# Idle semaphore increments at nine places of TensorE's local program, and five separating increments removed

**Profile.** One profiled execution on the slowest core, in us unless ns is written; L12 is line 12 of the kernel. 1 busy time (PEld: TensorE's weight loads), 2 busy tenths in 40 slices (PEclk: granted clock), 3 DMA queues, 4 the chain that ended last, 5 costly groups with the idle time before them and its releaser, 6 DMA issues. The chain is left out here.

```text
span 1905.4 us, 78082 instructions
## 1 busy us (share of the span) xinstructions
PE 1794.2 (94%) x31832; PEld 1267.3 (67%) x31832; DVE 1403.8 (74%) x3018; ACT 1529.1 (80%) x3083; POOL 1526.5 (80%) x795
## 2 busy tenths in 40 slices
PE   7998548999999999999999999999999999999996
PEld 4666424676767767677766767676766767666765
DVE  3698545777777777777777777778777777777764
ACT  4467546888888888888888888889888888888873
POOL 2488779888988888888888888889887888888840
PEclk8999579999999999999999999999999999999998
DMA  2600000101012010113011030101021010210101
GB/s 90 193 1 1 1 22 22 45 25 45 22 43 82 25 43 25 45 30 92 25 27 40 26 100 23 44 25 43 25 80 45 23 45 25 58 31 25 45 25 44
DMA packets 50212, 79.90 MB, mean 42 GB/s; under 512 B 13212, under 2 KB 35534, under 8 KB 49102
## 3 DMA queue, kind: packets, MB, share of 16 engines
q1 hardware_dynamic: 49181, 73.95, 14.1%
q10 hardware_dynamic: 528, 1.05, 0.2%
q0 software_dynamic: 160, 0.00, 0.0%
HBM read 23.48 MB, written 3.57 MB: 14 GB/s over the span
## 5 line engine op out<-in xcount | busy, mean ns | idle before, releaser
L1221 POOL TENSOR_TENSOR rot<-raw,tab 128x1024 f32<-128x1024 f32 x192 | 453.1, 2360 | 191.5 <-DVE raw L1302 136.2
L1639 PE MATMUL ps_l<-wqkv,xT 128*128 128x512 f32 x1152 | 576.3, 603 | 8.9 <-ACT raw L1474 4.3
L1223 POOL TENSOR_TENSOR raw<-raw,tab 128x1024 f32<-128x1024 f32 x192 | 453.8, 2364 | 15.1
L1273 DVE TENSOR_REDUCE ps_l<-sq 128x8 f32<-128x512 f32 x384 | 263.2, 691 | 112.6 <-ACT sq L1468 111.9
L1468 ACT ACTIVATE sq<-ps_l 128x512 f32<-128x512 f32 x384 | 230.6, 601 | 48.3 <-PE ps_l L1639 44.4
L1656 PE MATMUL ps_l<-ident,rot 128*128 128x128 f32 x1536 | 240.0, 280 | 20.0 <-POOL rot L1229 15.8
L1639 PEld LDWEIGHTS ps_l<-wqkv,xT 128*128 128x128 f32 x1152 | 191.0, 192 | 98.8 <-issue 47.2
L1656 PEld LDWEIGHTS ps_l<-ident,rot 128*128 128x128 f32 x1536 | 177.9, 142 | 94.8 <-issue 58.8
L1474 ACT ACTIVATE raw<-ps_l 128x512 f32<-128x512 f32 x384 | 225.6, 601 | 15.5 <-POOL rot L1229 15.5
L1302 DVE TENSOR_TENSOR raw<-raw,ps_l 128x1024 f32<-128x1024 f32 x192 | 229.6, 1217 | 5.4
L1228 POOL TENSOR_TENSOR rot<-rot,raw 128x1024 f32<-128x1024 f32 x96 | 226.7, 2362 | 7.5
(11 more groups left out here) (218 smaller groups left out, 3451.7 us busy)
## 6 DMA issues: line engine op xcount, KB each, us to landing
vs<-v_l SPq DMA_DIRECT2D x48, 390.0 KB, 4.0
vs<-v_l SPq DMA_DIRECT2D x120, 130.0 KB, 3.3
vs<-v_l SPq DMA_DIRECT2D x48, 260.0 KB, 4.1
wqkv<-in_wqkv SPq DMA_DIRECT2D x6, 1536.0 KB, 7.8
lwo<-in_lwo SPq DMA_DIRECT2D x48, 64.0 KB
vw_flat<-vw_rows SPq DMA_DIRECT2D x4, 616.0 KB
vw<-vw_flat SPq DMA_DIRECT2D x4, 576.0 KB, 4.9
lw<-in_w SPq DMA_DIRECT2D x6, 341.0 KB
```

Of the source, the lines that this page charges most:

```text
L1221: pool.tensor_tensor(w, r, tab[:, u, 2 * k, t:t + 1, :].broadcast_to([P, HEADS, DH]), ALU.mult).then_inc(rot_step, 1)
L1223: pool.tensor_tensor(r, r, tab[:, u, 2 * k + 1, t:t + 1, :].broadcast_to([P, HEADS, DH]), ALU.mult).then_inc(rot_step, 1)
L1273: dve.tensor_reduce(n2[:, t, 8 * j:8 * j + 8], sq[:, i % NSQ, :].rearrange("p (h d) -> p h d", d=DH), X_AXIS, ALU.add).then_inc(n2_done, 1)
L1639: pe.matmul(ring("project", t, j), xT[:, b, c0:c0 + P], w, start=True, stop=True).then_inc(proj_made if j < 4 else values_projected[t], 1)
```

**Starting point.**

| what | value |
|---|---|
| time, median of 3 runs | 1908.2 us (1905.19 to 1910.45) |
| the profiled execution: its time, its span | 1907.27 us, 1905.4 us |
| TensorE matmuls busy | 1794.2 us, 94% of the span, 31832 records |
| TensorE weight loads | 1267.3 us, 67%, 31832 records |
| ScalarE, GpSimd, VectorE busy | 80%, 80%, 74% |
| mean granted TensorE clock | 0.973 |

**Computes.**

```python
def attn_layer(x, Wqkv, qs, ksc, Wo):
    qkv = x @ Wqkv                                   # 128 -> 3 * 1024
    q, k, v = jnp.split(qkv, 3, -1)                  # 16 heads of 64
    q = l2norm(q) * qs
    k = l2norm(k) * ksc
    q = q * cos * scale + rotate_half(q) * sin * scale
    k = k * cos * inv + rotate_half(k) * sin * inv
    out = local_attention(q, k, v)                   # windows of 32 rows, keys of this and the last window
    return out @ Wo

def ffn_layer(x, g, bln, W1, b1, W2, b2):
    xn = (x - mu) / jnp.sqrt(var + 1e-05) * g + bln
    a, gate = jnp.split(xn @ W1 + b1, 2, -1)         # 2 * 341
    return a * gelu(gate) @ W2 + b2

for i in range(6):
    x = attn_layer(shift_tokens(x), ...) + x
    x = ffn_layer(shift_tokens(x), ...) + x
```

**Modification.** Three things change, and no data passes another way:

- The five separating increments go. Of each half they were six on TensorE (two ahead of `score`, four ahead of `weigh`; 288 in all), four on ScalarE and one on VectorE. The waits ahead of them stay.
- A new semaphore `idle`, for which nothing waits, is incremented a number of times ahead of the product `project(1, 4)` of halves 5, 10, 15, 20, 25, 30, 35, 40 and 45: 96, 84, 96, 84, 92, 92, 96, 96 and 96 times, 832 in all.
- A second table for a place ahead of `project(0, 1)` holds only zeros and adds no instruction.

```diff
+        IDLE = {(0, 1): [0, 0, 0, ...
+                          0, 0, 0, 0, 0, 0, 0, 0, 0, 0, 0, 0, 0, 0, 0, 0, 0],
+                (1, 4): [0, 0, 0, 0, 0, 96, 0, 0, 0, 0, 84, 0, 0, 0, 0, 96, 0, 0, 0, 0, 84, 0, 0, 0, 0, 92, 0, 0, 0, 0, 92, 0, 0, 0, 0, 96, 0, 0, 0, 0, 96, 0, 0, 0, 0, 96, 0, 0]}
...
+        idle = sem("idle")
...
-        gate_begins, score_begins, weigh_begins, aggr_begins, affine_begins = (
-            sem(n) for n in ("gate_begins", "score_begins", "weigh_begins", "aggr_begins", "affine_begins"))
...
@@ statistics, VectorE
-                dve.sem_inc(aggr_begins, 1)
@@ take_normalised, ScalarE
-                act.sem_inc(affine_begins, 1)
@@ gates, ScalarE
-                act.sem_inc(gate_begins, 1)
@@ project, TensorE
                 h = half(l, b, u)
+                if (t, j) in IDLE:
+                    for _ in range(IDLE[t, j][h]):
+                        pe.sem_inc(idle, 1)
@@ score, TensorE
                     pe.wait_ge(masked, q + 2)
-                    pe.sem_inc(score_begins, 1)
@@ weigh, TensorE
                 later(pe, o_out, q)
-                pe.sem_inc(weigh_begins, 1)
```

More of the change, by code:

```diff
@@ L979, in local_layers @@
                   2, 2]
+        IDLE = {(0, 1): [0, 0, 0, 0, 0, 0, 0, 0, 0, 0, 0, 0, 0, 0, 0, 0, 0, 0, 0, 0, 0, 0, 0, 0, 0, 0, 0, 0, 0, 0, 0,
+                          0, 0, 0, 0, 0, 0, 0, 0, 0, 0, 0, 0, 0, 0, 0, 0, 0],
+                (1, 4): [0, 0, 0, 0, 0, 96, 0, 0, 0, 0, 84, 0, 0, 0, 0, 96, 0, 0, 0, 0, 84, 0, 0, 0, 0, 92, 0, 0, 0, 0, 92, 0, 0, 0, 0, 96, 0, 0, 0, 0, 96, 0, 0, 0, 0, 96, 0, 0]}
         def ring(*product):
```

**After the run.** Slower: a run takes 6.8% more time than it did.

The kernel became slower by 6.8%: 2038.3 us (2036.4 to 2040.2), ratio to the kernel before 1.068, 95% interval 1.0662 to 1.0699. The prediction said 1902 us, 1893 to 1914.

A forecast was written before the change was run, and what follows sets the result against it. The prediction took TensorE to set the time in the local layers and summed -10.5 us (borders), +5.2 us (idle increments) and -1 us (dropped increments) to -6.3 us: 1902 us, between 1893 and 1914.

The forecast's parts named there:

- the price of an idle increment: On TensorE at nine places: 832 idle increments at 6.2 ns each add 5.2 us, part of it hidden behind queued matmuls.
- The other side that the prediction named: TensorE: increments take 25 ns, 20.8 us idling against 10.5 us gained, kernel near 1918 us; chance of slower 0.20.
- the borders: TensorE's score groups, local layers: instructions arrive in pieces of some 250, whose borders cause 15.9 us of waits.
- The term of -10.5 us: TensorE's score groups, local layers: moving borders removes two thirds of 15.9 us of waits, 10.5 us.
- the dropped increments: 288 separating increments dropped on TensorE leave no visible gap, ScalarE's and VectorE's are off the path; 1 us gained.

**Why the prediction was wrong.**

**The main cause.** The change put 832 increments into TensorE's stream in nine unbroken rows of 84 to 96. One increment takes 151 ns from start to start, and in such a row no matmul stands between two of them. TensorE is the engine that sets the end, and so nine gaps of 12.5 to 14.5 us, 124.7 us together, went straight into the time. With 208 small products at the same places, which are just as many instructions, the kernel took 1901.5 us instead of 2038.3 us; with 832 instructions that only wait it took 1998.6 us, with gaps of 87.1 us.

**The step that failed: the price of an idle increment.** The prediction took the rate at which a score group issues its instructions, 128 in 0.79 us, 6.2 ns each, and put it on the increments: 5.2 us for 832. They took 151 ns each, 24 times as much. The rate was measured rightly, but on another kind of instruction: on small products it nearly held (0.81 us for 96 instructions, 8.4 ns each). What stood against the transfer was in the trace of the kernel before: 109 times two semaphore instructions stood next to each other there, and never under 105 ns apart, 125 ns at the median. The other side that the prediction named, increments of 25 ns and 1918 us, was the right mechanism with a price six times too low, and so the range missed.

**Why one increment had looked free.** The kernel before had 288 of them on TensorE, and no gap stood beside them; the prediction took that for a small price. It was hidden work: none stood in a row, and matmuls were still queued. The gap after 84 increments is 12.53 us and after 96 it is 14.38 to 14.46 us, some 0.156 us for each one more, and both are about 0.6 us short of count times 156 ns. At the first place the row starts 0.74 us before the last queued matmul ends, so some 0.6 us of a row was hidden. With 864 increments placed singly the kernel took 1910.9 us, against 1902.5 us with none: 8.4 us for what would be 130 us in rows.

**The term that was missing: the clock.** The prediction had none. In each gap the granted clock fell from 2.4 to 1.2 GHz with no matmul running, and stayed there for a while after they began again: a stretch of work that takes 3.94 us where small products fill the place took 5.94 us behind the gap. Of the 133.0 us between the two profiled executions, 22.6 us are longer matmuls, and this stretch, taken at each of the nine places (1.6 to 2.6 us), makes 19.2 of them. The Trainium skill, "TensorE: Matmul & The Clock Gate", in "Seeing it yourself", shows a timeline in which the clock is throttled again after the last matmul. This trace agrees, with a mean granted clock of 0.57 over the gap of 14.38 us and 0.61 over the 5.94 us behind it.

**What was right: the borders.** The prediction read the waits of score groups (runs of 64 small products) for nothing, 15.9 us from 500 to 1860 us, as the arrival of the instruction stream in pieces, and took two thirds of that, 10.5 us, as the gain. The records bear the reading out. Counted along TensorE's stream, all 25 places of the kernel before at which two matmuls of a score group start more than 0.25 us apart stand at record 193 or 194 of a run of 256, and the instruction queue moved 257 packets of 16,384 bytes, 64 bytes for each of 256. The same remainder shows in every kernel run here. Taken in order, each packet belongs to one border: at the 25 stops the group went on 1.2 to 1.5 us after its packet had landed, and where no stop shows, the packet had landed 1.3 us earlier or more, 2.8 us at the median. So the group stops because its packet comes late. The Trainium skill, "Runtime: NRT & Kernel Launch", in "Instruction fetch mechanics", says that an engine's instruction memory is refilled in blocks of 16 KiB, 256 instructions, and that crossing a border is mostly hidden. The trace agrees with the size, and shows where it is not hidden: in groups that issue an instruction every 6 ns, for up to 1.3 us.

Moving the borders worked: over the whole span these waits fell from 17.3 to 2.1 us with the change, and to 3.3 us with small products. The term of -10.5 us measured -15.2 us; one wait of 1.8 us for copies of v, which did not show before, takes some of it back, so that the list of waits for nothing is 13.4 us shorter. It did not work by keeping borders out of score groups: 98 fall into them before and 100 with the change, but only 4 of them stop a group for over 0.25 us, where 25 did. Why fewer packets come late is not settled.

**A small term that was too small: the dropped increments.** Dropping the separators was put at 1 us, for the increments saved. With that alone the kernel was 5.8 us faster. Most of this is shorter waits (over the middle stretch of 27,000 matmuls the kernel gains 6.2 us, 4.8 of it in idle time), most likely because 119 fewer instructions move the borders; what the increments themselves cost was not measured apart. That is as much gain as the whole change with small products in place of the increments has over the kernel before (both 0.35%).

**What to carry to other kernels.**

An instruction that moves no data is not free on an engine that is never idle: here a semaphore instruction cost TensorE's sequencer 106 ns for waits already met and 151 ns for an increment, against 6 to 8 ns for an instruction of a small product. One between long products is nearly hidden (864 of them cost 8.4 us); a row of them is a stall that grows with its length, and the clock may fall during it. Take the price of an instruction from instructions of its own kind, start to start, where two of them stand next to each other, and if an instruction stream must be padded, pad it with small products, or first try what dropping a few instructions does.

**What the runs showed of the hardware that was not expected.**

- TensorE's sequencer passes a row of increments at 151 ns each and a row of instructions with met waits at 106 ns each (medians, in rows of 84 to 96); an instruction's own record lasts 51 ns in both cases, so the record's length is not its price.
- About 0.6 us of such a row was hidden behind queued matmuls, at each of the nine places.
- A border of the instruction transfers stands each 256 instructions, and a score group that it meets waits up to 1.3 us when its packet lands late: at the stops of the kernel before, the group went on 1.2 to 1.5 us after the landing. Some 2.5 instructions more or fewer per half change which groups wait: 25 stops over 0.25 us before, 4 with the change, at nearly as many borders in score groups (98 and 100).
- The same borders show next to nothing in weigh groups, the other long runs of small products: of 96 that fall into them in the kernel before, one shows in the list of waits, with 0.2 us. The longer wait of weigh, 1.8 to 2.4 us in four of the kernels, is no border: it stands at record 181 or 117 of a run of 256, each time ahead of the same group near the end, whose copies of v land 0.2 to 0.3 us before it starts. It is the wait for these copies. Why weigh groups are spared was not tried.
